# Graph-attention layer on eight cores: bv by a broadcast load, Wq rounded between the first affine maps, four transposes of the identity before the first product

## The edit

bv is loaded with a broadcast over all partitions on SyncE's queue, and the row of ones, the product and the copy are gone, with the wait of the fourth query block. Four transposes of the identity into that block's bank stand in the product's place. ScalarE rounds chunk 0 of Wq after its first affine map, and chunks 1 and 2 after its third. Many instructions change places in the written orders of the four engines, none in the steady loop of the feed-forward part.

```diff
-    ("U", 0, 7), ("U", 0, 10), ("U", 0, 2), ("S", 0, 0), ("U", 0, 5), ("U", 0, 8), ("U", 0, 11), ("S", 0, 1),
+    ("U", 0, 7), ("U", 0, 10), ("U", 0, 2), ("S", 0, 0), ("U", 0, 5), ("U", 0, 8), ("S", 0, 1), ("U", 0, 11),
...
-    ("W", 0, 2), ("S", 1, 0), ("W", 0, 3), ("U", 1, 2), ("U", 1, 5), ("S", 1, 1), ("P", 1, 0), ("R", 0, 2),
+    ("W", 0, 2), ("S", 1, 0), ("W", 0, 3), ("U", 1, 2), ("U", 1, 5), ("S", 1, 1), ("R", 0, 2), ("P", 1, 0),
...
-    ("C", 0, "C11"), ("R", 1, 0), ("W", 1, 2), ("W", 1, 3), ("R", 1, 1), ("C", 0, "C21"), ("R", 1, 2),
-    ("M", 1, 1), ("R", 1, 3), ...
+    ("C", 0, "C11"), ("R", 1, 0), ("W", 1, 2), ("W", 1, 3), ("R", 1, 1), ("C", 0, "C21"), ("M", 1, 1),
+    ("R", 1, 2), ("R", 1, 3), ...
...
             sp.dma_start(w_raw[2][:, :, :], wqkvo[2]).then_inc(w_loaded[2], 16)
+            sp.dma_start(bv_all[:, :], rows_dram[0].partition_broadcast(P)).then_inc(bv_loaded, 16)
...
@@ GpSimd
             weight_lo(1, slice(0, KC // 2))
-            fill_neg(0)
             rstd_of(0, TILES, NT, TILES)
             weight_lo(3, slice(0, KC))
+            fill_neg(0)
             bias_x(0)
+            fill_neg(1)
+            fill_neg(2)
             bias_x(1)
...
@@ ScalarE
-            act.dma_start(bv_row, rows_dram[0:1, :]).then_inc(bv_row_loaded, 16)
...
-            def take_bv():
-                act.wait_ge(bv_spread, 1)
-                act.activation(bv_all[:, :], lin[KC - 1], ACT.Copy).then_inc(bv_ready, 1)
...
             first_hi(0, 0)
+            wq_hi_of(0)
             first_hi(0, 1)
             first_hi(0, 2)
+            wq_hi_of(1)
+            wq_hi_of(2)
             first_hi(0, 3)
-            wq_hi_of(0)
-            take_bv()
-            wq_hi_of(1)
             first_raw(0, 2)
             first_raw(0, 3)
-            wq_hi_of(2)
             wq_hi_of(3)
...
@@ VectorE
-            dve.memset(ones_row, 1.0).then_inc(ones_filled, 1)
...
             nx_raw(0, 0)
             first_lo(0, 0)
-            nx_raw(0, 1)
-            first_lo(0, 1)
             wq_lo_of(0)
             ln_stats(2)
             ln_stats(3)
             ln_aggr(2)
             ln_aggr(3)
+            nx_raw(0, 1)
             ln_eps(2, 4)
-            wq_lo_of(2)
+            first_lo(0, 1)
+            first_lo(0, 2)
             ln_norm(2)
             ln_norm(3)
-            first_lo(0, 2)
-            first_lo(0, 3)
+            wq_lo_of(2)
             wq_lo_of(3)
...
             ln_stats(4)
             ln_stats(5)
+            ln_stats(6)
             ln_aggr(4)
             ln_aggr(5)
-            ln_stats(6)
+            ln_aggr(6)
+            ln_stats(7)
+            ln_aggr(7)
             weight_lo(1, slice(KC // 2, KC))
-            ln_stats(7)
-            ln_aggr(6)
-            ln_aggr(7)
...
@@ TensorE
                         for m in range(KC):
-                            if c == 0 and m == KC - 1:
-                                pe.wait_ge(bv_ready, 1)
                             pe.matmul(lin[bank_of("U", 0, 3 * m)][:, tokens], w_hi[0][:, c, m * P:(m + 1) * P],
...
             token_transposes(0, range(2))
-            pe.wait_ge(ones_filled, 1)
-            pe.wait_ge(bv_row_loaded, 16)
-            pe.matmul(lin[KC - 1], ones_row, bv_row, start=True, stop=True).then_inc(bv_spread, 1)
+            for _ in range(TILES):
+                pe.transpose(lin[KC - 1][:, 0:P], ident[:, :], ident[:, :])
             first_queries(0, range(FIRST_CHUNKS))
```

More of the change, by code:

```diff
@@ L162, in adj_layer @@
             mask = sb("mask", [P, NT, NODES], U8)
-            bv_row, ones_row = probT[0:1, 0].rearrange("p h n -> p (h n)"), expd[0:1, 0].rearrange("p t n -> p (t n)")
             nxT_hi, nxT_raw, nxT_lo = [nx_hi0, nx_hi1], [nx_raw0, nx_raw1], [nx_lo0, nx_lo1]
@@ L233, in adj_layer @@
         w_split = [None] + [sem(f"w{c}_split") for c in "kvo"]
-        mask_loaded, cols_loaded, bv_row_loaded, bo_loaded, b2_loaded = (
-            sem(f"{n}_loaded") for n in ("mask", "cols", "bv_row", "bo", "b2"))
-        ones_filled, bv_spread, bv_ready = sem("ones_filled"), sem("bv_spread"), sem("bv_ready")
+        mask_loaded, cols_loaded, bv_loaded, bo_loaded, b2_loaded = (
+            sem(f"{n}_loaded") for n in ("mask", "cols", "bv", "bo", "b2"))
         filled, ident_done = sem("filled"), sem("ident_done")
@@ L431, in _ @@
             bias_x(3)
-            fill_neg(1)
             w2_lo_of(0)
             bias_x(4)
-            fill_neg(2)
             bias_x(5)
@@ L441, in _ @@
             w1_lo_a(0)
-            w2_lo_of(1)
             rstd_of(1, 2, 3, 3)
+            rstd_of(1, 3, 4, 4)
             fill_neg(3)
-            rstd_of(1, 3, 4, 4)
             w1_sums(1)
             rstd_of(1, 4, 5, 5)
+            w2_lo_of(1)
+            w1_lo_s(1)
+            w1_lo_a(1)
+            rstd_of(1, 5, 6, 6)
             bias_x1(4)
-            w1_lo_a(1)
-            w1_lo_s(1)
-            rstd_of(1, 5, 6, 6)
+            t1_sum(4)
+            bias_x1(5)
             rstd_of(1, 6, 7, 7)
             t3_sum(4)
-            t1_sum(4)
-            t1_sum(5)
             rstd_of(1, 7, 8, 8)
             t3_sum(5)
+            t1_sum(5)
+            t3_sum(6)
             t1_sum(6)
-            bias_x1(5)
-            t3_sum(6)
             t1_sum(7)
@@ L628, in _ @@
             first_hi(1, 1)
+            first_raw(1, 2)
             first_hi(1, 2)
             first_hi(1, 3)
-            first_raw(1, 2)
             first_raw(1, 3)
@@ L634, in _ @@
             take_q(0, 0)
+            weight_hi(2)
             take_q(0, 1)
-            weight_hi(2)
             take_q(0, 2)
+            affine(0, nxT_hi, nx_hi_done)
             weight_hi(3)
-            affine(0, nxT_hi, nx_hi_done)
+            take_q(0, 3)
             affine(0, nxT_raw, nx_done)
-            take_k(0, 0)
             affine(1, nxT_hi, nx_hi_done)
@@ L644, in _ @@
             affine(2, nxT_hi, nx_hi_done)
-            take_q(0, 3)
+            take_k(0, 0)
             take_k(0, 1)
+            take_k(0, 2)
             affine(2, nxT_raw, nx_done)
+            take_k(0, 3)
             affine(3, nxT_hi, nx_hi_done)
             affine(3, nxT_raw, nx_done)
-            take_k(0, 2)
-            take_k(0, 3)
             exponent(0, 0)
@@ L659, in _ @@
             att_hi(0, 0)
+            take_k(1, 1)
             take_probT(0, 1)
-            take_k(1, 1)
             att_hi(0, 1)
+            take_q(1, 2)
+            w1_hi_a(0)
+            take_k(1, 2)
+            ln2_affine(0)
             w2_hi_of(1)
-            ln2_affine(0)
+            ln2_affine(1)
+            take_k(1, 3)
+            take_q(1, 3)
             ln2_hi(0)
[L666 to L670, removed]
             ln2_hi(1)
-            take_q(1, 3)
             exponent(1, 0)
@@ L675, in _ @@
             ln2_affine(2)
+            w1_hi_a(1)
             att_hi(1, 0)
             exponent(1, 1)
-            w1_hi_a(1)
-            ln2_hi(2)
             ln2_affine(3)
             w1_hi_s(1)
+            ln2_hi(2)
             ln2_hi(3)
@@ L685, in _ @@
             ln2_affine(4)
+            gelu(0, "C11")
+            h_hi_of(0, "C11")
+            ln2_affine(5)
             ln2_hi(4)
-            gelu(0, "C11")
-            ln2_affine(5)
-            h_hi_of(0, "C11")
             gelu(0, "C21")
@@ L694, in _ @@
             ln2_hi(5)
+            ln2_hi(6)
             snap(1, 0)
-            ln2_hi(6)
+            t_hi_of(0)
             ln2_hi(7)
-            t_hi_of(0)
             t_hi_of(1)
@@ L712, in _ @@
             gelu(1, "C22")
+            gelu(1, "C21")
             h_hi_of(1, "C22")
-            gelu(1, "C21")
             gelu(1, "C12")
@@ L929, in _ @@
             ln_aggr(3)
+            nx_raw(0, 1)
             ln_eps(2, 4)
-            wq_lo_of(2)
+            first_lo(0, 1)
+            first_lo(0, 2)
             ln_norm(2)
             ln_norm(3)
-            first_lo(0, 2)
-            first_lo(0, 3)
+            wq_lo_of(2)
             wq_lo_of(3)
             nx_raw(1, 0)
+            nx_raw(1, 1)
+            first_lo(0, 3)
             first_lo(1, 0)
-            nx_raw(1, 1)
             first_lo(1, 1)
@@ L961, in _ @@
             nx_lo(3)
-            dve.wait_ge(bv_ready, 1)
+            dve.wait_ge(bv_loaded, 16)
+            mask_and_shift(0, 0)
             take_v(0, 0)
-            mask_and_shift(0, 0)
             take_v(0, 1)
+            take_v(0, 2)
             normalise(0, 0)
-            take_v(0, 2)
             take_v(0, 3)
@@ L983, in _ @@
             mask_and_shift(1, 0)
+            ln2_norm(2)
             residual(0, 3)
-            ln2_norm(2)
             normalise(1, 0)
@@ L989, in _ @@
             take_v(1, 1)
+            ln2_norm(3)
             mask_and_shift(1, 1)
-            ln2_norm(3)
             take_v(1, 2)
@@ L994, in _ @@
             normalise(1, 1)
+            take_v(1, 3)
+            residual(1, 0)
+            ln2_var(4)
             ln2_lo(2)
-            residual(1, 0)
```

(6 more changed lines are left out.)

## What the kernel has to compute

```python
nx = _layernorm(x, ln1_g, ln1_b)
q = (nx @ Wq + bq).reshape(B, S, HEADS, HEAD_DIM)
k = (nx @ Wk + bk).reshape(B, S, HEADS, HEAD_DIM)
v = (nx @ Wv + bv).reshape(B, S, HEADS, HEAD_DIM)
scores = jnp.einsum('bqhd,bkhd->bhqk', q, k) / np.sqrt(HEAD_DIM)
scores = jnp.where(adj_mask[:, None, :, :], scores, NEG)
attn = jax.nn.softmax(scores, axis=-1)
out = jnp.einsum('bhqk,bkhd->bqhd', attn, v).reshape(B, S, H)
x = x + (out @ Wo + bo)
nx = _layernorm(x, ln2_g, ln2_b)
x = x + gelu(nx @ W1 + b1) @ W2 + b2      # exact gelu
```

## Baseline

| | |
|---|---|
| time, median of 3 runs | 294.7 us (294.69 to 295.14) |
| profiled execution, its time | 295.08 us |
| its span, slowest core | 293.5 us (cores: 292.3 to 293.5) |
| PE busy | 281.0 us, 96% |
| DVE / ACT / POOL busy | 160.8 / 145.0 / 132.4 us |
| share of PE in the chain that ended last | 91% |
| PE busy from 0 to 20 us | 11.99 us |
| PE busy from 20 to 90 us | 70.00 us |
| PE busy from 90 to 130 us | 39.31 us |

### One profiled run, no edit

The page is one execution under the profiler, slowest core; times in us unless marked ns, Lnnn a source line. Parts: engine busy times, 40 slices in busy tenths (PEclk is TensorE's granted clock), DMA queues, the critical chain, the costliest instruction groups (busy, mean ns, idle before and its releaser), DMA issues.

```text
span 293.5 us, 5225 instructions; the slowest of 8 cores (292.3 to 293.5 us)
## 1 busy us (share of the span) xinstructions
PE 281.0 (96%) x1774; PEld 232.1 (79%) x1774; DVE 160.8 (55%) x228; ACT 145.0 (49%) x224; POOL 132.4 (45%) x103
## 2 busy tenths in 40 slices
PE   0999999999999999999999999999999999999995
PEld 0599888888888788878888888888888888888884
DVE  2678998763517997576936244243252342432453
ACT  2655941544660396566855354364454354542400
POOL 1215691085160322667396732934754556353000
PEclk9999999999999999999999999999999999999999
DMA  6996000400004000000114004005013031020034
GB/s 175 312 270 223 1 2 0 145 2 0 2 4 107 0 2 2 1 2 1 35 39 128 15 2 143 1 0 145 0 31 113 2 95 49 2 73 0 0 109 180
DMA packets 5932, 17.73 MB, mean 60 GB/s; under 512 B 785, under 2 KB 1169, under 8 KB 5394
## 3 DMA queue, kind: packets, MB, share of 16 engines
q1 hardware_dynamic: 5760, 17.37, 19.5%
q10 hardware_dynamic: 146, 0.02, 0.1%
HBM read 15.29 MB, written 2.10 MB: 59 GB/s over the span
## 4 chain that ended last, share of the span: by engine, by line
PE 91%; DVE 5%; DMA 1%; issue 1%; ACT 0%; DVEq 0%; ACTq 0%
PE lin L89 8%; PE lin L91 7%; PE lin L90 7%; PE ps_out L89 5%; PE ps_r L89 5%; PE ps_r L91 5%; PE ps_out L90 5%; PE ps_r L90 5%; PE ps_out L91 5%; PE ps_x L89 5%; PE ps_x L91 5%; PE ps_x L90 5%; PE ps_z L91 3%; PE ps_z L90 3%; PE ps_z L89 3%; PE lin L1106 2%
## 5 line engine op out<-in xcount | busy, mean ns | idle before, releaser
L883 DVE TENSOR_TENSOR x<-ps_r,x 128x512 f32<-128x512 f32 x30 | 20.7, 691 | 56.6 <-PE ps_r L91 56.6
L590 ACT ACTIVATE snaps<-ps_x 128x512 f32<-128x512 f32 x21 | 12.6, 599 | 37.4 <-PE ps_x L91 37.4
L873 DVE TENSOR_TENSOR h_lo<-h_lo_raw,h_hi 128x512 fp32r<-128x512 f32 x32 | 22.9, 721 | 11.0 <-ACT h_hi L612 11.0
L407 POOL TENSOR_TENSOR w_lo<-w_lo_raw,w_hi 128x1024 fp32r<-128x1024 f32 x7 | 16.8, 2400 | 26.6 <-ACT w_hi L561 26.6
L412 POOL TENSOR_TENSOR w_lo<-w_lo_raw,w_hi 128x1024 fp32r<-128x1024 f32 x8 | 19.2, 2396 | 15.6 <-ACT w_hi L565 15.6
L605 ACT ACTIVATE h_lo_raw<-h_lo_raw,cols 128x512 f32<-128x512 f32 x21 | 15.2, 724 | 22.2 <-DVE h_lo_raw L868 22.2
L89 PE MATMUL ps_out<-w_hi,h_lo 128*128 128x512 f32 x64 | 25.0, 390 | 0.1
L90 PE MATMUL ps_out<-w_lo,h_hi 128*128 128x512 f32 x64 | 24.9, 389 | 0.0
L91 PE MATMUL ps_out<-w_hi,h_hi 128*128 128x512 f32 x64 | 24.9, 389 | 0.0
L334 POOL TENSOR_TENSOR rstd<-var_eps,minus_half 128x1 f32<-128x1 f32 (+2 forms) x12 | 8.9, 740 | 33.1 <-DVE var_eps L842 26.4
L89 PE MATMUL ps_r<-w_hi,h_lo 128*128 128x512 f32 x60 | 23.5, 391 | 0.0
(11 more groups left out here) (189 smaller groups left out, 774.2 us busy)
## 6 DMA issues: line engine op xcount, KB each, us to landing
w_lo_raw<-in_w SPq DMA_DIRECT2D x16, 512.0 KB, 5.4
x<-in_x SPq DMA_DIRECT2D x8, 256.0 KB, 10.2
out<-x SPq DMA_DIRECT2D x7, 256.0 KB, 2.0
wq_lo_raw<-in_wqkvo SPq DMA_DIRECT2D x1, 1024.0 KB, 8.7
wk_lo_raw<-in_wqkvo SPq DMA_DIRECT2D x1, 1024.0 KB, 11.8
wv_lo_raw<-in_wqkvo SPq DMA_DIRECT2D x1, 1024.0 KB, 14.8
wo_lo_raw<-in_wqkvo SPq DMA_DIRECT2D x1, 1024.0 KB, 18.6
bo_all<-in_rows SPq DMA_DIRECT2D x1, 256.0 KB, 16.8
```

The source lines that it names most:

```text
L407: pool.tensor_tensor(w1_lo[n % 2][:, 4:8], w1_raw[n % 2][:, 4:8], w1_hi[n % 2][:, 4:8].bitcast(F32), ALU.subtract).then_inc(w1s_split, 1)
L590: act.activation(snaps[:, j], ps_x[:, :], ACT.Copy).then_inc(snap_done[j], 1)
L873: dve.tensor_tensor(lo, raw, hi.bitcast(F32), ALU.subtract).then_inc(h_split[c], 1)
L883: dve.tensor_tensor(x[:, tile], acc_bank(n, tile), x[:, tile], ALU.add).then_inc(acc_added, 1)
```

## Expected

TensorE, busy from about 20 us, bounds the end; before that it waits for rounded operands. Earlier rounding 0.85 us plus bank hold 0.3 us make 1.15 us, or 0.6 at the low clock; middle 0.9, so 293.8 us, range 292.7 to 294.8.

## Timing with the edit

Change in run time: -0.37%.

The changed kernel took 294.0 us against 295.1 us for the kernel before in the same runs, a ratio of 0.9963 with a 95% interval of 0.9954 to 0.9972: 1.1 us, or 0.37%. Two of its ten executions, of 315.2 and 333.4 us with a lower granted clock on some cores, are left out of the 294.0 us and of the ratio. The span of the slowest core was 292.6 us in the profiled execution (293.5 before), that of the other seven 290.7 to 291.6.

What follows compares the result with a forecast made beforehand.

Steps and rivals of the forecast that it cites:

- The first product waits for the rounding of Wq: Start of TensorE's query work: rounding chunk 0 of Wq right after the first affine map brings it forward some 0.85 us.
- The hold of the bank: Fourth block of the first query products: its wait for the copy of bv out of its bank goes, 0.3 us.
- The clock: TensorE's level before 20 us: 0.6 us gained if it rises when it did before, 1.15 us if as much earlier.
- The transposes of the identity: Ahead of the query products: the four fill time in which TensorE has nothing else, as the product of bv did.
- The broadcast of bv stands ahead of loads that are used much later: SyncE's load queue: the broadcast puts 256 KB ahead of loads used much later; no cost in time was given.
- The later moves count as nothing: Second group's moves in the order: may give back a short wait of 0.5 us or open one; counted as nothing.
- The strongest way to a slower kernel: VectorE's tile 7 statistics ahead of its half of Wk: 0.9 us more there starts keys about 27.6 us, giving 295.1 us.

Runs made afterwards that it cites:

- the kernel with the earlier start: Kernel before with bv's broadcast, four transposes and ScalarE's and VectorE's new orders up to the end of the first group's query work, later orders as before: ratio 0.9993.

## Review

### Why the prediction came near, and which of its steps were wrong

The main cause of the measured 1.1 us is that TensorE's query work starts earlier and runs partly at the higher clock, and that ScalarE's new order keeps a late load of Wo from taking this back. In one traced execution of each kernel the mean core's span fell by 1.6 us (293.0 to 291.4), 1.1 us of it ahead of the first key product; the other 0.5 us lie behind it and are taken up below. With the broadcast of bv, the four transposes and the new front orders alone, the first key product came 1.2 us earlier on the mean core (25.51 against 26.71 us) and the time hardly moved (ratio 0.9993, interval 0.9984 to 1.0001). With ScalarE's order between Wk and the first exponent changed as well, it was 0.9966 (0.9953 to 0.9979). The whole change gave 0.9963 (0.9954 to 0.9972).

**Direction and size.** A gain of 0.9 us was forecast, 1.1 us was measured. That the sum was near is in part luck: a product that it took for a filler bound the start, and a collision that it did not see took the gain back, and the change happens to mend both; and where the first product came less early than its sum has it, 0.5 us came from a stretch that it counted as nothing.

**"The first product waits for the rounding of Wq": half of it.** In the kernel before, the rounding of chunk 0 ended at 12.02 us and the product that spread bv at 12.11 us, and the first query product started at 12.16 us. Both bound it, and the chain of waits named the product, not the rounding. The prediction took that product for a filler of idle time. With a one-row product of the same shape put into the changed kernel in place of the transposes, the slowest core had Wq rounded at 11.05 us and still started at 12.44 us, and on the mean core the first query product (11.90 us against 11.85) and the first key product (26.76 us against 26.71) came as late as before. With the product gone and the rounding in its old place, the first query product stood 4.3 us behind TensorE's first transposes, against 4.2 us before and 3.8 us with the whole change: for this start both had to go. The time is another matter: the kernel with the one-row product still ran at 0.9973 (0.9963 to 0.9984) of the kernel before. In the trace that gain lies behind the first key product, but the traced execution was its slowest, and how much the others won at the start is not shown. The forecast start of 0.85 us earlier came out as 0.67 us on the mean core. It took the end of the rounding for the start of the product, and between the two lie 0.15 us after the change as well (11.59 and 11.74 us on the slowest core).

**The hold of the bank: mis-sized.** 0.3 us was the difference of two busy times, 1.34 and 1.05 us. Between the starts of the groups 1.14 us became 0.99 us on the slowest cores: 0.15 us. The first group of four takes some 0.14 us more than the 0.85 us of the next groups even when nothing holds it.

**The clock: the right two bounds.** The prediction bracketed the gain with a switch at the same moment and one that moves with the start. Both happened, on different cores of one execution: the slowest core switched at 17.6 us, as before, and three of eight had the higher level from the first query product on (11.3 us or earlier), where the earliest switch before was at 15.2 us. From the first query product to the first key product the mean core took 14.9 us before and 14.5 us after. With the one-row product in the changed kernel, where the bank is free and the switch came as late as before (mean 17.0 us), it took 14.9 us again, so these 0.4 us go with the earlier switch and not with the bank. The Trainium skill, TensorE: Matmul & The Clock Gate, What's actually happening, says of this clock that "the default state is throttled, and activity releases the throttle", and that the moment shifts between runs of one kernel, by 0.5 us either way for matmuls issued back to back. The trace agrees that every core starts at the lower level; in the size of the shift it does not, with 10.7 to 17.6 us between cores that run the same program, and here the measurement decides.

**The transposes of the identity: not what won.** They were held to be neutral, and for the time they are. Without them the ratio was 0.9963 (0.9950 to 0.9977), the same. They do bring the switch forward on some cores (mean 13.8 us with them, 15.6 us without; the earliest core of each of the five kernels that have them was at 10.7 to 11.8 us, that of the two changed ones that lack them at 14.1 and 14.6 us), but a core with the higher level at 11.4 us then waited 0.40 us for GpSimd's part of Wq and 0.44 us for VectorE's normalised tile, and the slowest core, which sets the time, was one where the switch came late all the same. The first key product came at 25.6 us on the mean core either way.

**"The broadcast of bv stands ahead of loads that are used much later": wrong, and the costliest miss.** Wo's product is late, but its rounding is not: ScalarE rounds it right after the third query copy, at 29.8 us on the slowest core before. Wo landed there by 28.2 us at the latest. With 256 KB more ahead of it, it landed as late as 30.2 to 30.5 us, and an earlier start brings ScalarE to it sooner, at about 27.9 us. With the broadcast, the transposes and the new front orders alone, ScalarE waited 2.33 us on the worst core, the copy of the fourth query block behind it was late, and TensorE stood still for 1.40 us, more than the 1.2 us that the mean core's start had won. The Trainium skill, TensorE: Matmul & The Clock Gate, Architectural detail: the array is 16× 32×32, not 1× 128×128, calls ScalarE and VectorE strict first-in, first-out; the traces agree for ScalarE, with the copy behind the rounding as in the written order. Issuing the broadcast behind Wo, with the old late orders kept, gave 0.9965 (0.9952 to 0.9978), and keeping the broadcast where it was but taking ScalarE's new order between the rounding of Wk and the first exponent gave 0.9966 (0.9953 to 0.9979). In neither did TensorE wait for the copy, which shows that the collision is what the later orders repair.

**"The later moves count as nothing": wrong for one of them.** The prediction weighed only the second group's moves and their waits of about 0.5 us. Against the kernel with the earlier start the late orders are worth 0.3%, and one stretch of ScalarE's order, ahead of the first exponent, carries that. The mean core shows it less than the time does: with the front alone it was already 0.9 us shorter (291.9 against 292.8 us), but the slowest of eight only 0.3 us (293.1 against 293.4 us), because a stall on any one core is enough.

**The strongest way to a slower kernel: did not happen.** VectorE's half of Wk ended at 26.32 us against a first key product at 26.86 us, although the statistics of tile 7 ran ahead of it. All of VectorE's front work had come forward too, and the subtraction took 2.00 us where it had taken 2.85 us.

**Left open: 0.5 us behind the first key product.** From there to the end of the span the mean core took 265.8 us in the changed kernel and 266.3 us before. It does not come from the written orders: with the broadcast of bv and the transposes alone, every order as before, the cores without a stall took 265.6 to 266.1 us. About 0.3 us of it lie ahead of the second feed-forward part (118.2 against 118.5 us). Before, VectorE added the third output block to x 0.93 us after the start of the last product that it waits for, on all eight cores, and TensorE later waited 0.5 us for the probabilities; in all seven other kernels it was 0.56 or 0.57 us, and that wait is gone. The late orders bring two waits of TensorE of their own, 0.4 us for the copies after the second layer norm and 0.3 us for the hidden layer's remainder, and the stretch is no longer for them. What made VectorE start late before, and what the rest of the 0.5 us is, stays open.

### What to carry to other kernels

When work is brought forward, follow every engine that shares its operands to the next load that it waits for: here a gain of 1 us at the start was lost 10 us later behind a weight that was "used much later", because its rounding was not late and stood ahead of something urgent in an in-order queue. Look for the stall on every core and not only on the slowest of one trace, since the time is the latest of eight and a stall on one core takes the whole gain. And when two things end within 0.1 us of the start that is to move, as the rounding and the spreading product did, removing one does not move that start.

### What the runs showed of the hardware that was not expected

- The same program on eight cores of one chip reached the higher clock level anywhere from 10.7 to 17.6 us in one execution, and from 15.2 to 17.9 us in the kernel before. With a product of one row (2.07 us long) ahead of the query work the switch came at 14.6 to 18.4 us, with nothing there at 14.1 to 16.7 us, and with four full transposes (1.06 us) at 10.7 to 17.6 us: the longer busy time did not bring the earlier switch. These are one traced execution each.
- Loads of 1 MB from one queue land at times that differ by 3 us and more between the cores (Wo at 25.1 to 28.2 us before, 26.6 to 30.6 us after), with the same issue order on all of them.
- One addition of VectorE started 0.93 us after the start of the product that it waits for on all eight cores of the kernel before, and 0.56 or 0.57 us after it on all cores of the seven other kernels. The cause is not shown.
